# Products of known features inside the segment sums' loops, counts by a one-column matmul, two chunks to a PSUM bank

**Trace summary.** The page is one execution under the profiler, slowest core; times in us unless marked ns, Lnnn a source line. Parts: engine busy times, 40 slices in busy tenths (PEclk is TensorE's granted clock), DMA queues, the critical chain, the costliest instruction groups (busy, mean ns, idle before and its releaser), DMA issues. The chain is left out here.

```text
span 7201.7 us, 101134 instructions
## 1 busy us (share of the span) xinstructions
PE 4841.8 (67%) x23414; PEld 3614.9 (50%) x23415; DVE 4047.7 (56%) x12932; ACT 1325.8 (18%) x4469; POOL 3530.5 (49%) x4046
## 2 busy tenths in 40 slices
PE   5774557786888888867985556844443336668965
PEld 3112335454666667656874334633333334448854
DVE  7895554146999989942115554254443332666532
ACT  0000002123333322231221003220010002332111
POOL 3625774115666577521116774237757770770023
PEclk6896778898999989978997777955555555665587
DMA  0002333325666634214553332011121120000045
GB/s 29 2 1 79 105 104 73 110 78 168 213 212 211 178 121 127 81 32 143 194 165 109 105 104 51 14 40 52 52 38 26 26 25 23 8 8 0 0 150 170
DMA packets 328106, 617.34 MB, mean 86 GB/s; under 512 B 94074, under 2 KB 212539, under 8 KB 317712
## 3 DMA queue, kind: packets, MB, share of 16 engines
q0 software_dynamic: 149360, 314.71, 16.8%
q1 hardware_dynamic: 178332, 300.87, 12.4%
q10 hardware_dynamic: 260, 0.02, 0.0%
HBM read 506.64 MB, written 108.70 MB: 85 GB/s over the span
## 5 line engine op out<-in xcount | busy, mean ns | idle before, releaser
L681 PE MATMUL sum_ps<-sum_rows,sum_oh 128*125 128x257 f32 (+1 forms) x1760 | 647.7, 532 | 513.3 <-DMA sum_rows<-z,sum_idx_s 224.6
L681 PEld LDWEIGHTS sum_ps<-sum_rows,sum_oh 128*125 128x125 f32 x1760 | 439.1, 261 | 721.1 <-issue 458.2
L247 POOL DMA_INDIRECT sorted_by_src<-graph_by_src_records,graph_by_src_row x416 | 438.1, 1053 | 399.6 <-POOLq L61 162.9
L581 POOL DMA_INDIRECT sum3a_rows<-z,sum3a_idx_s x440 | 418.0, 950 | 338.4 <-ACT sum3a_rec_s L567 205.9
L1125 DVE TENSOR_REDUCE scores_top<-scores_ps 125x8 f32<-125x1024 f32 x440 | 534.3, 1216 | 43.1 <-PE scores_ps L1199 21.9
L1013 POOL DMA_INDIRECT scores_rows<-kv,scores_idx_s x440 | 419.5, 953 | 256.1 <-issue 193.1
L581 POOL DMA_INDIRECT sum3b_rows<-z2t,sum3b_idx_s x440 | 416.9, 947 | 189.6 <-issue 118.6
L581 POOL DMA_INDIRECT sum_rows<-z,sum_idx_s x440 | 417.8, 950 | 156.3 <-issue 128.8
L581 POOL DMA_INDIRECT sum_rows<-y,sum_idx_s x440 | 417.9, 950 | 145.3 <-issue 129.1
L681 PE MATMUL sum3a_ps<-sum3a_rows,sum3a_oh 128*125 128x128 f32 x880 | 225.9, 437 | 344.0 <-DMA sum3a_rows<-z,sum3a_idx_s 306.1
L681 PE MATMUL sum3b_ps<-sum3b_rows,sum3b_oh 128*125 128x64 f32 x880 | 211.6, 421 | 354.4 <-DMA sum3b_rows<-z2t,sum3b_idx_s 312.2
(11 more groups left out here) (631 smaller groups left out, 11270.1 us busy)
## 6 DMA issues: line engine op xcount, KB each, us to landing
net1r_w<-in_L_ffn_W SPq DMA_DIRECT2D x64, 1024.0 KB
v_sorted<-scores_rows SPq DMA_DIRECT2D x110, 512.0 KB, 4.6
att_rows<-v_sorted SPq DMA_DIRECT2D x110, 512.0 KB
net_w<-in_L_ffn_W SPq DMA_DIRECT2D x60, 512.0 KB
net_w<-in_L_ffn_w SPq DMA_DIRECT2D x16, 1024.0 KB
out<-net1r_y SPq DMA_DIRECT2D x32, 256.0 KB, 6.5
out<-net_y SPq DMA_DIRECT2D x28, 256.0 KB, 3.9
sum_rows<-y,sum_idx_s POOLq DMA_INDIRECT x440
```

Source lines behind the costliest of these rows:

```text
L247: pool.indirect_dma_start(table.sorted_d, bass.IndirectOffsetOnAxis(ap=table.row[:, n:n + 1], axis=0), table.records[:, n * FIELDS:(n + 1) ...
L581: pool.indirect_dma_start(rows[st.slot][:].rearrange("p (u f) -> p u f", u=BATCH)[:, u, 0:width], None, table, bass.IndirectOffsetOnAxis(a ...
L681: ins = nc.tensor.matmul(ps[st.slot % 2][:, u * 512:u * 512 + wide], oh[st.slot][:, u * 128:u * 128 + P], rows[st.slot][:, u * wide:(u + 1 ...
```

**Starting point.**

- time, median of 3 runs: 7213.71 us (7212.42 to 7219.42)
- the profiled execution's own time: 7203.71 us
- its span: 7201.7 us
- TensorE busy, share of the span: 4841.8 us, 67%
- VectorE: 4047.7 us, 56%
- GpSimd: 3530.5 us, 49%
- ScalarE: 1325.8 us, 18%
- `sum0`, from the first gather to the last one's issue: 619.9 to 1170.5 us
- `sum2`: 3847.9 to 4398.5 us
- `sum3a`: 4771.9 to 5322.7 us
- `sum3b`, first to last start of its matmuls: 5385.9 to 5939.2 us
- `out0`, first to last start of its projection's matmuls: 1191.4 to 1251.0 us
- `out3`, the same: 5969.6 to 6087.5 us

**Computes.**

```
# layer 0
msgs = feat[src]
neigh_sum = jax.ops.segment_sum(msgs, dst, num_segments=N_NODES)
deg = jax.ops.segment_sum(jnp.ones((src.shape[0],), dtype=feat.dtype), dst, num_segments=N_NODES)
h_neigh = neigh_sum / jnp.maximum(deg, 1.0)[:, None]
h_neigh = h_neigh @ W_neigh.T
h_self = feat @ W_self.T + b_self
return h_self + h_neigh
...
# layer 3
x = gcn_conv(x, src, dst, W1, b1, n)        # 256 -> 128, a segment sum over the edges
x = jax.nn.relu(batch_norm(x, g1, be1))
feats.append(x)
x = gcn_conv(x, src, dst, W2, b2, n)        # 128 -> 64, another
x = jax.nn.relu(batch_norm(x, g2, be2))
feats.append(x)
cat = jnp.concatenate(feats, axis=1)        # node features (256), first (128) and second (64)
return jax.nn.relu(cat @ Wfc + bfc)
```

**Patch.**

`segment_sum` takes a fifth job, `beside`: after the four steps of an iteration, 25 times, ScalarE copies one tile of known features (one 128 x 125 block for each source) into `lhs`, TensorE multiplies it by the weights loaded at the stage's start, and VectorE adds the 125 x 256 product, or writes it with the bias, into an array on the chip. `sum0` does the two blocks of `yf` with `W_self` onto `x`; `sum3a` the two blocks of `yf` with `Wfc[0:256]` and the bias into `y`; `sum3b` `x1f` with `Wfc[256:384]` onto `y`. `out0` then has only the neighbours' blocks, `out3` only `x2f`, and adds `y` in place of the bias. Counting in `sum0` becomes a matmul of the one-hot with one column of ones into a third and fourth PSUM buffer, and an addition of one column; the rows are 256 wide. The four chunks' products lie 256 words apart, two to a PSUM bank, in all sums.

```diff
@@ -538,12 +538,14 @@
         return bass.ds(self.k * BATCH * width, BATCH * width)
 
 
-def edge_steps(eng, steps, body):
-
-    loops = (steps - SLOTS) // SLOTS
+def edge_steps(eng, steps, body, each=None):
+
+    loops = (steps - SLOTS) // SLOTS if each is None else T
     with eng.Fori(0, loops) as i:
         for r in range(SLOTS):
             body(Step(i, r))
+        if each is not None:
+            each(i)
     for k in range(loops * SLOTS, steps):
         body(Step(k // SLOTS, k % SLOTS))
 
@@ -607,29 +609,52 @@
     return tiles
 
 
-def segment_sum(nc, c, name, table, width, rec, blk, chunks, acc, count, clear=True):
+def segment_sum(nc, c, name, table, width, rec, blk, chunks, acc, count, clear=True, beside=None):
 
     wide = width + (1 if count else 0)
     steps = chunks // BATCH
     with Stage(nc, name) as s:
         rec_s = [s.sb(f"rec_s{h}", [EC, BATCH * FIELDS]) for h in range(SLOTS)]
         idx_s = [s.sb(f"idx_s{h}", [EC, BATCH], I32) for h in range(SLOTS)]
-        rows = [s.sb(f"rows{h}", [EC, BATCH * wide]) for h in range(SLOTS)]
+        rows = [s.sb(f"rows{h}", [EC, BATCH * width]) for h in range(SLOTS)]
         oh = [s.sb(f"oh{h}", [EC, BATCH * 128]) for h in range(SLOTS)]
-        ps = [s.ps(f"ps{h}", [P, BATCH * 512]) for h in range(2)]
+        ps = [s.ps(f"ps{h}", [P, BATCH * 256]) for h in range(2)]
+        ps_c = [s.ps(f"ps_c{h}", [P, 512]) for h in range(2)] if count else None
+        if beside is not None:
+            sources, onto, add, row = beside
+            ps_b = s.ps("ps_b", [P, 512])
+            w = [s.sb(f"w{k}", [128, D]) for k in range(len(sources))]
+            bias = s.sb("bias", [P, D]) if row is not None else None
+            lhs = s.sb("lhs", [128, len(sources) * P])
+            loaded, brought, projected, taken = s.sem("loaded"), s.sem("brought"), s.sem("projected"), s.sem("taken")
+            loads = 16 * (len(sources) + (row is not None))
         landed = [s.sem(f"landed{h}") for h in range(SLOTS)]
-        staged, zeroed, go, counted = s.sem("staged"), s.sem("zeroed"), s.sem("go"), s.sem("counted")
+        staged, zeroed, go = s.sem("staged"), s.sem("zeroed"), s.sem("go")
 
         onehots, used, added = s.sem("onehots"), s.sem("used"), s.sem("added")
-        adds = s.sem("adds")
+        adds, counts = s.sem("adds"), s.sem("counts")
         with s.block() as block:
+            if beside is not None:
+                @block.sync
+                def _(sp):
+                    for k, (_, _, wd) in enumerate(sources):
+                        sp.dma_start(w[k][:], wd).then_inc(loaded, 16)
+                    if row is not None:
+                        sp.dma_start(bias[:], row.rearrange("o f -> (o f)").partition_broadcast(P)).then_inc(loaded, 16)
+
             @block.scalar
             def _(act):
                 def body(st):
                     act.wait_ge(used, done(st, SLOTS))
                     act.wait_ge(onehots, done(st, SLOTS))
                     stage_records(nc, act, rec, rec_s, idx_s, staged, st)
-                edge_steps(act, steps, body)
+
+                def bring(i):
+                    act.wait_ge(projected, i + 1)
+                    for k, (src, ch, _) in enumerate(sources):
+                        ins = nc.scalar.copy(lhs[:, k * P:(k + 1) * P], src[:, bass.ds(i * P + ch * N, P)])
+                    ins.then_inc(brought, 1)
+                edge_steps(act, steps, body, bring if beside is not None else None)
 
             @block.gpsimd
             def _(pool):
@@ -639,9 +664,6 @@
             def _(dve):
                 dve.sem_inc(onehots, SLOTS)
                 dve.sem_inc(added, SLOTS)
-                if count:
-                    for r in rows:
-                        nc.vector.memset(r[:].rearrange("p (u f) -> p u f", u=BATCH)[:, :, width], 1.0).then_inc(counted, 1)
                 if clear:
                     nc.vector.memset(acc[:], 0.0).then_inc(zeroed, 1)
                     dve.wait_ge(zeroed, 1)
@@ -656,32 +678,62 @@
                     tiles = tiles_of(nc, dve, mybir.EngineType.DVE, blk, st)
                     dve.wait_ge(used, done(st))
                     for u, b in enumerate(tiles):
-                        to = acc[:, bass.ds(b * wide, wide)]
+                        to = acc[:, bass.ds(b * wide, width)]
                         last = u == BATCH - 1
-                        nc.vector.tensor_tensor(to, to, ps[st.slot % 2][:, u * 512:u * 512 + wide], ALU.add
+                        if count:
+                            n = acc[:, bass.ds(b * wide + width, 1)]
+                            nc.vector.tensor_tensor(n, n, ps_c[st.slot % 2][:, u:u + 1], ALU.add
+                                                    ).then_inc(counts, 1)
+                            dve.wait_ge(counts, BATCH * st.k + u + 1)
+                        nc.vector.tensor_tensor(to, to, ps[st.slot % 2][:, u * 256:u * 256 + width], ALU.add
                                                 ).then_inc(added if last else adds, 1)
 
                         dve.wait_ge(added if last else adds, done(st) if last else (BATCH - 1) * st.k + u + 1)
+
+                def take(i):
+
+                    dve.wait_ge(projected, i + 2)
+                    to = onto[:, bass.ds(i * D, D)]
+                    other = bias[:] if row is not None else to
+                    if add or row is not None:
+                        nc.vector.tensor_tensor(to, other, ps_b[:, 0:D], ALU.add).then_inc(taken, 1)
+                    else:
+                        nc.vector.tensor_copy(to, ps_b[:, 0:D]).then_inc(taken, 1)
 
                 for k in range(2):
                     make(Step(0, k))
-                edge_steps(dve, steps, body)
+                if beside is not None:
+                    dve.sem_inc(taken, 1)
+                    dve.wait_ge(loaded, loads)
+                edge_steps(dve, steps, body, take if beside is not None else None)
 
             @block.tensor
             def _(pe):
                 pe.sem_inc(used, SLOTS)
-                if count:
-                    pe.wait_ge(counted, SLOTS)
 
                 def body(st):
                     pe.wait_ge(landed[st.slot], 16 * BATCH * (st.turn + 1))
                     pe.wait_ge(onehots, done(st))
                     pe.wait_ge(added, done(st, 2))
                     for u in range(BATCH):
-                        ins = nc.tensor.matmul(ps[st.slot % 2][:, u * 512:u * 512 + wide], oh[st.slot][:, u * 128:u * 128 + P],
-                                               rows[st.slot][:, u * wide:(u + 1) * wide], start=True, stop=True)
+                        ins = nc.tensor.matmul(ps[st.slot % 2][:, u * 256:u * 256 + width], oh[st.slot][:, u * 128:u * 128 + P],
+                                               rows[st.slot][:, u * width:(u + 1) * width], start=True, stop=True)
+                        if count:
+                            ins = nc.tensor.matmul(ps_c[st.slot % 2][:, u:u + 1], oh[st.slot][:, u * 128:u * 128 + P], c["ones"][:, 0:1],
+                                                   start=True, stop=True)
                     ins.then_inc(used, 1)
-                edge_steps(pe, steps, body)
+
+                def project(i):
+                    pe.wait_ge(brought, i + 1)
+                    pe.wait_ge(taken, i + 1)
+                    for k in range(len(sources)):
+                        ins = nc.tensor.matmul(ps_b[:, 0:D], lhs[:, k * P:(k + 1) * P], w[k][:], start=(k == 0),
+                                               stop=(k == len(sources) - 1))
+                    ins.then_inc(projected, 1)
+                if beside is not None:
+                    pe.sem_inc(projected, 1)
+                    pe.wait_ge(loaded, loads)
+                edge_steps(pe, steps, body, project if beside is not None else None)
 
 
 def turn_one_hots(nc, c, ps_t, oh, step):
@@ -1701,7 +1753,7 @@
 
 
 def turn_project(nc, c, name, sources, wide, combine, before=None, roots=(), after=None, make=None, width=D, columns=None, mid=None, row=None,
-                 table=None, out=None, tail=None, side=(), onto=None):
+                 table=None, out=None, tail=None, side=(), onto=None, ahead=None):
 
 
 
@@ -1716,7 +1768,7 @@
     with Stage(nc, name) as s:
         w = [s.sb(f"w{k}", [kp, wide]) for k, (_, kp, _, _) in enumerate(sources)]
         bias = s.sb("bias", [P, wide]) if row is not None else None
-        lift = [s.sb(f"lift{u}", [P, wide]) for u in range(2)] if row is not None and onto is None else None
+        lift = [s.sb(f"lift{u}", [P, wide]) for u in range(2)] if ahead is not None else None
         buf = [s.sb(f"buf{u}", [P, width]) for u in range(3)]
         xs = [s.sb(f"xs{u}", [cw, nch * P]) for u in range(3)]
         col = s.sb("col", [128, nch]) if columns is not None else None
@@ -1877,9 +1929,7 @@
                             dve.wait_ge(laid, t + 1)
                         dve.wait_ge(multiplied, t + 1)
```

(26 more changed lines are left out.)

**Forecast.** The prediction took the sums as bound by GpSimd's gathers and the projections as waiting on little but TensorE. Its terms, -46 us (`out3`), -12 us (`out0`) and +6 us (`sum0`), gave -52 us, 7162 us, range 7135 to 7190 us.

**After the run.** Change in run time: -0.95%.

The changed kernel took 7144.03 us (median of 4, 7140.68 to 7146.37), the kernel before 7213.07 us beside it (median of 4, 7208.56 to 7219.42): ratio 0.9905, 95% interval 0.9893 to 0.9917, 69 us less. The two profiled executions differ by 63 us (spans 7201.7 and 7138.7 us). TensorE is busy for more of it, 4956.0 us (69%) with 880 more matmul records, where it was 4841.8 us (67%).

What follows compares the result with a forecast made beforehand.

Steps and rivals of the forecast that it cites:

- The sums are paced by GpSimd's gathers, and what is added is hidden.: In the segment sums, 440 gathers make 547 of 554 us; added work is hidden while a step stays under 5.0 us.
- `out3`, layer 3's projection: -46 us forecast.: In `out3`, 6 of 14 passes a tile go, 0.34 us each: 50 us, of which -46 us was taken.
- The part held back for VectorE's and ScalarE's chains: In `out3`, these chains behind TensorE keep a part of the 50 us, leaving -46 us.
- `out0`, layer 0's projection: -12 us forecast.: In `out0`, 4 of 16 passes of 0.15 us go, 0.6 us a tile, 15 us; -12 us was taken.
- GpSimd's bias additions: In `out0`, these stay, so the 15 us of removed passes was taken as -12 us.
- `sum0`, layer 0's segment sum: +6 us forecast.: In `sum0`, +6 us allowed because TensorE's step at the half clock would exceed 5.0 us.
- TensorE's step: In `sum0`, a step would take 3.8 us with the products at the full clock, about 6.5 us at the half clock.
- The eight one-column passes of a step: In `sum0`, these passes with their weight loads add an estimated 1.5 us to TensorE's step.
- VectorE's column additions: In `sum0`, four small additions with their waits add 0.7 us to VectorE's 3.5 us step; 4.3 us with the product's quarter, hidden.
- A busier TensorE should be granted more.: In `sum0`, more work should raise TensorE's granted clock from a mean of 0.75; +6 us was allowed nonetheless.
- The way to end slower.: `sum0` stays at the half clock: 110 steps of 6.5 us, +165 us less 58 us, near 7320 us; chance of slower 0.07.
- The sum, -52 us, 7162 us.: Whole kernel: -46 us for `out3`, -12 us for `out0`, +6 us for `sum0`; chance of faster 0.88.

**Why the prediction was right, and where it was off.**

The main cause of the 69 us is that two projections, in which TensorE sets the pace, make fewer passes for each tile (`out0` twelve in place of sixteen, `out3` eight in place of fourteen), while the segment sums that now make them are paced by GpSimd. In the profiled executions `out3` went from 117.9 to 72.4 us and `out0` from 60.1 to 43.0 us, together 62.6 of 63 us. With layer 3's products put back into their projection the kernel took 7195.9 us, with layer 0's put back 7171.1 us, with both 7219.0 us, beside 7144.0 us changed and 7213.2 us before.

**The sums are paced by GpSimd's gathers, and what is added is hidden.** Right. The gathers of `sum0` ran 550.6 us before and 550.7 us after, though TensorE's busy time rose from 323 to 467 us; those of `sum3a`, layer 3's first segment sum, 550.8 and 550.4 us. Without any product in the loops `sum0`'s gathers took 551.0 us, with three times the product of layer 0 550.4 us.

**`out3`, layer 3's projection: -46 us forecast.** It was -45.5 us, and that near by luck, since two errors cancelled. The forecast took 2.0 us for the six passes that each tile loses, from the mean of the stage, which mixed both clock levels. In a settled tile they cost 2.74 us (6.55 us against 3.81 us, both at the half clock), 68 us over 25 tiles. But the first ten tiles gave only 8.6 us (24.5 us before, 15.9 us after) in place of 27 us: before, TensorE did them at the full clock from the second tile on, after at the half clock. The other fifteen gave 37.0 us in place of 41 us, as two stretches before were granted 0.64. The part held back for VectorE's and ScalarE's chains wasn't kept: TensorE's wait of 1.07 us for VectorE stood in the settled tile before as well. What took the gain down from 68 us was the clock.

**`out0`, layer 0's projection: -12 us forecast.** It was -17.1 us. The term was mis-sized: in a settled tile a removed pass took 0.21 us (2.55 to 1.69 us a tile for four), not the 0.15 us that an average over wide passes, narrow passes and turns gave. The sixteen later tiles gave 13.9 us. A part was held back as the forecast allowed, but not by GpSimd's bias additions, which ran 0.70 us apart and ahead of the tiles: the first nine tiles gave 3.2 us in place of 7.7 us, and TensorE waited in them for VectorE's scaling of the next tile, up to 0.81 us.

**`sum0`, layer 0's segment sum: +6 us forecast.** +0.1 us in the gathers and +2.1 us in the tail after them. TensorE's step was over-sized: 2.6 us at the full clock where I had 3.5 us and the product, 5.1 us at the half clock and 1.8 us for the product in one step of four, where I had 6.5 us in all. The eight one-column passes of a step, for which I took 1.5 us from no row, made 0.6 us of it at the full clock (0.65 us a chunk, 0.50 us before). VectorE's column additions cost 0.29 us each from start to start of the next, 1.2 us a step where I had 0.7 us; its 388 us of 570 had room for it.

**"A busier TensorE should be granted more."** This is the step that failed. The granted clock of `sum0` fell from 0.74 to 0.70 with more work, and to between 0.52 and 0.54 in the three forms that have the one-column counts without the product. With each count made twice and no product TensorE was busy for 722 of 728 us at 0.50, and the kernel took 7351.3 us. What the full clock followed was the product, a run of four passes of 256 columns with no one-column pass between them: with it in the loop each of the 25 rises to the full level came 1.4 to 4.8 us after its start, without it there were 3 to 5 rises in the same 520 us. The Trainium skill (TensorE: Matmul & The Clock Gate, What's actually happening) has the same two levels and lets the full one follow recent busy time. By that rule the step stood to gain the full clock; the runs don't agree, with 140 us without a gap at 0.50 where the products were left out.

**The way to end slower.** I gave it as `sum0` stuck at the half clock with steps of 6.5 us. It was nearer than a chance of 7 in 100 says: the changed kernel's half-clock step is 5.1 us and the product against 5.0 us, and in the kernel without layer 0's product eight more one-column passes a step made it real, +180 us. That the changed kernel escaped it was not for the reason given: the added product brought the clock back, more load by itself did not.

**The sum, -52 us, 7162 us.** Measured -69 us, 7144 us, inside the range of 7135 to 7190 us; 5 us of the rest is `out0`, 4 us `sum0`, 3 us the stretches that the change leaves alone. The remaining 6 us between the difference of the medians (69) and that of the profiled executions (63) belongs to no stage that a trace shows; the profiled execution of the kernel before, 7203.7 us, lies below the four times measured beside the changed kernel (7208.6 us at the lowest). Stretches that the change doesn't touch differ by up to 5 us from kernel to kernel: the gathers of the next layer's scores took 816.3, 815.9 and 815.7 us in the three kernels with layer 0's product in the loop, 821.0 to 821.3 us in the four that count by a matmul without it, 817.7 us before. Why stays open; it makes layer 0's move look like 27 us where its own stages show 19 us (17.6 us in `out0`, 1.7 us in the tail of `sum0`).

**What to carry to other kernels.**

Independent work was hidden here in loops that another engine paces, and worth its full length in the settled tiles of the stage it left, where it was the pace: count the removed passes at the clock level the stage really has, tile against tile in order of time, and the first tiles, which run without the tail, by themselves, not by the mean of the stage.
